# A fused model block on one core: one expert word less ahead of ScalarE's first scaling, and three small weight products moved

## The chip, the core and the metric

The kernel runs on one core of a Trainium2 chip. The core has TensorE (PE in the profile; its weight loads are PEld), VectorE (DVE), ScalarE (ACT), GpSimd (POOL) and SyncE (SP), and 16 DMA engines which the queues of SP and of ScalarE feed. The metric is the device time of one launch in microseconds.

## What is computed

A tensor x of 32 batches by 32 positions by 128 channels goes through four residual stages:

```python
x = x + _L0_cond_ref(x, zX, zY, zR, 1, 1)       # second differences in both directions + growth term
x = x + (einsum('bnh,boh->bno', x, W[subject]) + b[subject][:, None])   # one 128x128 matrix of 8 per batch
hidden_i  = einsum('bsd,fd->bsf', x, wi)
hidden_i += ALPHA * einsum('bsr,fr->bsf', einsum('bsd,rd->bsr', x, common_wi_a), common_wi_b)
hidden_i += _expert_lora(x, expert_ids, experts_wi_a, experts_wi_b)
hidden_o  = einsum('bsf,df->bsd', relu(hidden_i), wo)
hidden_o += ALPHA * einsum('bsr,dr->bsd', einsum('bsf,rf->bsr', hidden_i, common_wo_a), common_wo_b)
hidden_o += _expert_lora(hidden_i, expert_ids, experts_wo_a, experts_wo_b)
x = x + hidden_o
x = x + attention-weighted pooling over the 32 positions (tanh, scores, masked softmax)
```

ALPHA is 2. The subject of each batch (one of 8) also names its expert.

## The kernel before

Channels lie on the partitions, tokens along the rows. The 1024 tokens are cut into three parts of 256, 256 and 512 tokens (`PARTS`, part 0, 1 and 2); the hidden layer has four blocks of 128 units (K = 4). Every engine has an order written out by hand, with semaphore waits between engines; nothing is scheduled by a planner. The order of calls at the end of each engine's block is the order in which it works.

What matters at the start of the program:

- **DMA.** SP issues the loads one after another: x of part 0 (`x_t`), `second`, `common`, `w_subject`, `x_next` (x of part 1 and the identity), `w_in`, `b_in`, `late` (part 2), `w_out`, `pool_in`. ScalarE issues `first`.
- **Expert words.** DVE packs the subjects of eight batches into one integer word, four words in all (`words`). An engine that copies a subject's matrix from `wsub` into `wb` needs the word of that batch in a register: `load_words(engine, w0, w1)` (the load's line is 212) reads words w0 to w1-1, and `gather(b0, b1)` makes the copies (line 336). Batches 5, 6, 7, 13, 14 and 15 are copied by POOL from its own registers, the others by ScalarE: 0 to 4 need word 0, 8 to 12 need word 1, 16 to 31 need words 2 and 3. Ahead of `gather(0, 8)` ScalarE loads words 0 and 1, and behind it words 2 and 3.
- **The common corrections.** The common low-rank products are folded into the weights. ScalarE scales `common_wi_a` by ALPHA into `twice` (line 399). PE multiplies it with `common_wi_b` into `PS_WI` (line 1011, four products), and adds the base weights `w_in` by products with the identity (`add_base`, line 779). ScalarE casts the sum to `wih` (line 353); DVE makes the rest `wil`. `common_out(k)` (line 773) is the same for the output weights: four products of 128x128 into `PS_WO`, read by DVE much later (`sum_wo`, after `wo_done`).
- **The first part's way.** `second_difference` (line 767) gives PE's share of stage one. `subject_rows(0)` (line 792) multiplies x1 by `wb` for eight batches; ScalarE copies the result to `y` (`copy_rows`, line 341); PE turns it (`turn_rows`, line 801); DVE adds into `x2h` (line 517). Then `high_products(0)` (line 854) needs `x2h` and `wih`.

PE's order before, from the first products on: the bias product (line 1007), line 1011, `common_out(0)`, `common_out(1)`, `second_difference(1)`, `subject_rows(0)`, `add_base(0, 1, 2)`, `turn_rows(0)`, `add_base(3)` (which releases the cast to `wih`), `common_out(2)`, `common_out(3)`, `high_products(0)`, `subject_rows(1)` and so on.

Of the kernel before, what the change touches and what calls it, by code (L numbers as in the profile page):

```python
# [68 lines left out]
def program(nc, first, x_t, second, x_next, late, w_subject, common, w_in, b_in, w_out, pool_in, out):  # L69
    with ExitStack() as ctx:  # L70
# [118 lines left out]
        def tokens(i):  # L189
            return slice(P * PARTS[i][0], P * (PARTS[i][0] + PARTS[i][1]))  # L190
# [18 lines left out]
        def load_words(engine, w0, w1):  # L209

            engine.wait_ge(s["words_ready"], 1)
            return nc.values_load_multi_w_load_instructions(  # L212
                words[0:1, w0:w1], engines=(engine.engine,), min_val=0, max_val=(E ** WORD - 1) * D)[1]
# [116 lines left out]
        def _(act):  # L330
            def gather(b0, b1):

                for b in range(b0, b1):
                    if b not in HELPED:
                        at = place(act, word[b // WORD], b)
                        act.copy(wb[:, b], wsub[:, bass.ds(at, D)]).then_inc(s["wb_ready"], 1)  # L336

            def copy_rows(i):
                act.wait_ge(s["rows_done"], i + 1)
                gs = groups(i)  # L340
                act.copy(y[:, gs], PS_ROWS[i][:, 0:P * PARTS[i][1]].rearrange("p (g d) -> p g d", d=D))\  # L341
                    .then_inc(s["rows_ready"], 1)
# [12 lines left out]
            def split_low(i):  # L355
                act.wait_ge(s["low_ready"], i + 1)
                act.copy(lowh[:, tokens(i)], low[:, tokens(i)]).then_inc(s["lowh_ready"], 1)  # L357
# [36 lines left out]
            act.dma_start(first_sb[:], first).then_inc(s["d_first"], 16)  # L394
            act.wait_ge(s["warm_ready"], 1)
            act.activation(warmed[:], warm[:], ACT.Tanh)
            word = dict(enumerate(load_words(act, 0, 2)))
            act.wait_ge(s["d_common"], 16)
            act.activation(twice[:], com[:, COMMON["wi_a"]], ACT.Copy, scale=ALPHA).then_inc(s["twice_ready"], 1)
            act.wait_ge(s["bias_done"], 1)  # L400
            act.copy(bias[:], PS_BIAS[:, 0:B]).then_inc(s["bias_ready"], 1)
            act.wait_ge(s["d_wsub"], 16)
            gather(0, 8)
            word |= dict(enumerate(load_words(act, 2, 4), 2))
            copy_rows(0)
            gather(8, 11)
            split_wi(0)
# [2 lines left out]
            copy_rows(1)  # L410
            act.wait_ge(s["d_bin"], 16)
            act.copy(b1h[:], bin_[:]).then_inc(s["b1h_ready"], 1)
            split_low(0)
            act.wait_ge(s["d_wout"], 16)
            act.copy(a2h[:], wout[:, W_OUT["a"]]).then_inc(s["a2h_ready"], 1)
# [326 lines left out]
        def _(pe):  # L742
# [27 lines left out]
            def common_out(k):  # L770

                wo_a = com[:, COMMON["wo_a"]]
                return pe.matmul(PS_WO[:, D * k:D * (k + 1)], wo_a[:, P * k:P * (k + 1)], com[:, COMMON["wo_b"]],
                                 start=True, stop=True)

            def add_base(*ks):
                for k in ks:
                    cols = slice(P * k, P * (k + 1))
                    last = pe.matmul(PS_WI[:, cols], ident, win[:, W_IN["base"]][:, cols], start=False, stop=k == K - 1)  # L779
                return last  # L780
# [16 lines left out]
            def turn_rows(i):  # L797
                g0, n = PARTS[i]
                pe.wait_ge(s["rows_ready"], i + 1)
                for g in range(n):  # L800
                    last = pe.transpose(PS_Y[i][:, P * g:P * (g + 1)], y[:, g0 + g], ident)  # L801
                last.then_inc(s["y_done"], 1)
# [36 lines left out]
            def low_block():  # L839
                pe.wait_ge(s["x2l_ready"], 3)  # L840
                o, wh, _, _, vl, _, _ = base(2, 0)
                pe.matmul(o, wh, vl, start=False, stop=False)
# [5 lines left out]
            def high_products(i):  # L848

                pe.wait_ge(s["x2h_ready"], i + 1)  # L850
                for k in range(K):
                    o, wh, _, vh, _, start, _ = base(i, k)
                    pe.wait_ge(s["wih_ready"], k // 2 + 1)
                    pe.matmul(o, wh, vh, start=start, stop=False)  # L854

            def rest_products(i):

                for k in range(K):
                    o, _, wl, vh, _, _, _ = base(i, k)
                    pe.wait_ge(s["wil_ready"], k // 2 + 1)  # L860
                    pe.matmul(o, wl, vh, start=False, stop=False)  # L861
# [149 lines left out]
                pe.matmul(PS_WI[:, cols], twice[:], com[:, COMMON["wi_b"]][:, cols], start=not cols.start, stop=False)  # L1011
            pe.wait_ge(s["across_ready"], 1)
            common_out(0)
            common_out(1)
            pe.wait_ge(s["d_x1"], 16)
            second_difference(1)
            pe.wait_ge(s["x1_ready"], 1)
# [2 lines left out]
            add_base(0, 1, 2)  # L1020
            turn_rows(0)
            add_base(3).then_inc(s["wi_done"], 1)
            common_out(2)
            common_out(3).then_inc(s["wo_done"], 1)
            high_products(0)
# [155 lines left out]
```

## Time and profile before

| | before |
|---|---|
| median of 3 runs | 50.69 us (50.46, 50.69, 52.41) |
| the profiled execution's own time | 50.56 us |
| its span in the profile | 48.7 us |
| PE busy | 43.8 us (90%) |
| DVE busy | 33.0 us (68%) |
| ACT busy | 23.5 us (48%) |
| POOL busy | 18.5 us (38%) |
| granted TensorE clock, mean | 0.992 |

The page divides the span in 40 slices of 1.2 us. PE's row reads 3997499999999999999999999999999999989600: full but for the start, a hole in the fifth slice (4.9 to 6.1 us), and the end. The chain of work that ended last is 79% PE.

PE carries out a product of float32 operands as two MATMUL instructions, so four products of line 1011 appear in the trace as eight; products of the split operands (`x2h`, `wih` and the like) are one each. The chain of waits gives a PE piece the time from the end of what came before it to its own end.

### The profile page before, as it was taken

What the parts mean: (1) busy time and instruction counts of PE and PEld (TensorE: products, weight loads), DVE (VectorE), ACT (ScalarE), POOL (GpSimd) and SP (SyncE); (2) the same over time, 40 slices, a digit from 0 to 9 for tenths busy, and PEclk for the clock granted to TensorE, in tenths of its full rate; (3) what the DMA queues carried; (4) which work ended last, traced back from release to release, by engine and by line L of the source; (5) the groups of instructions that cost most, each with busy time, mean ns of one, the idle gap of its engine ahead of it and who ended that gap; (6) DMA issues with size and microseconds to landing.
All of it is one profiled execution on the core that took longest, in us unless ns stands there. A gap on an engine that the chain in (4) does not pass through costs nothing.

```text
span 48.7 us, 1194 instructions
## 1 busy us (share of the span) xinstructions
PE 43.8 (90%) x388; PEld 37.3 (76%) x388; DVE 33.0 (68%) x89; ACT 23.5 (48%) x76; POOL 18.5 (38%) x37
## 2 busy tenths in 40 slices
PE   3997499999999999999999999999999999989600
PEld 3996397977999988786785787688899989959400
DVE  2339999399669599999829999392954460666610
ACT  0910363783469979980406422475592011556600
POOL 5219359935980900801999940000003300050000
PEclk9999999999999999999999999999999999999996
DMA  0396999941000000000000000000000000000091
GB/s 0 99 226 210 366 356 379 409 150 28 0 0 0 0 0 0 0 0 0 7 7 0 0 0 0 0 13 0 0 0 0 0 0 0 0 0 13 0 363 67
DMA packets 1910, 3.28 MB, mean 67 GB/s; under 512 B 224, under 2 KB 1120, under 8 KB 1904
## 3 DMA queue, kind: packets, MB, share of 16 engines
q1 hardware_dynamic: 1616, 2.99, 18.2%
q10 hardware_dynamic: 288, 0.22, 1.3%
q8 instruction: 3, 0.05, 0.5%
q14 instruction: 3, 0.02, 0.1%
HBM read 2.69 MB, written 0.52 MB: 66 GB/s over the span
## 4 chain that ended last, share of the span: by engine, by line
PE 79%; DMA 5%; DVE 4%; ACTq 2%; issue 1%; ACT 1%; DVEq 1%
PE bank L746 15%; PE bank L747 14%; PE bank L754 12%; DMA x_sb<-x_t 5%; PE bank L792 4%; PE bank L996 3%; PE bank L767 3%; PE bank L812 3%; PE bank L854 2%; PE bank L1011 2%; PE bank L867 2%; PE bank L779 2%; ACTq L212 2%; PE bank L964 2%; PE bank L801 2%; PE bank L861 2%
## 5 line engine op out<-in xcount | busy, mean ns | idle before, releaser
L565 DVE SCALAR_TENSOR_TENSOR hl<-bank,hh 128x512 fp32r<-128x512 f32 x8 | 5.3, 686 | 2.2 <-ACT hh L361 2.2
L361 ACT ACTIVATE hh<-bank 128x512 fp32r<-128x512 f32 x8 | 4.8, 600 | 3.2 <-PE bank L754 3.0
L336 ACT COPY wb<-wsub 128x128 f32 x26 | 6.0, 300 | 0.5 <-DMA wsub<-w_subject 0.5
L269 POOL TENSOR_TENSOR part<-e,rden 128x128 f32<-128x128 f32 (+1 forms) x2 | 0.7, 346 | 13.6 <-DVE rden L625 13.6
L759 PE MATMUL bank<-const-float32-0.0 128*128 128x128 f32 x16 | 3.5, 397 | 0.8 <-PEq L1172 0.8
L746 PE MATMUL bank<-hh,woh 128*128 128x256 f32 (+1 forms) x12 | 4.0, 336 | 0.0
L746 PE MATMUL bank<-hh,a2h 128*128 128x256 f32 (+1 forms) x12 | 4.0, 333 | 0.0
L759 PEld LDWEIGHTS bank<-const-float32-0.0 128*128 128x128 f32 x16 | 3.3, 308 | 0.7 <-issue 0.7
L754 PE MATMUL bank<-hl,woh 128*128 128x256 f32 (+1 forms) x12 | 3.8, 320 | 0.0
L747 PE MATMUL bank<-hh,wol 128*128 128x256 f32 (+1 forms) x12 | 3.8, 319 | 0.0
L747 PE MATMUL bank<-hh,a2l 128*128 128x256 f32 (+1 forms) x12 | 3.8, 318 | 0.0
L253 POOL TENSOR_TENSOR rest<-centre,grow 128x256 f32<-128x256 f32 (+1 forms) x3 | 2.6, 878 | 2.4 <-DVE along L468 2.3
L746 PE MATMUL bank<-lowh,b1h 128*128 128x512 f32 x8 | 3.3, 414 | 0.0
L341 ACT COPY y<-bank 128x256 f32<-128x256 f32 (+1 forms) x3 | 1.3, 445 | 3.9 <-PE bank L792 3.9
L754 PE MATMUL bank<-lowl,b1h 128*128 128x512 f32 x8 | 3.1, 391 | 0.0
L747 PE MATMUL bank<-lowh,b1l 128*128 128x512 f32 x8 | 3.1, 390 | 0.0
L263 POOL TENSOR_TENSOR x1b<-x,bias 128x256 f32<-128x256 f32 (+1 forms) x2 | 1.7, 832 | 3.3 <-DVE x L505 2.4
L366 ACT ACTIVATE attn<-bank,pin 128x64 f32<-128x64 f32 (+1 forms) x3 | 1.0, 330 | 3.7 <-PE bank L964 3.7
L357 ACT CAST lowh<-low 128x256 fp32r<-128x256 f32 (+1 forms) x3 | 1.4, 477 | 2.7 <-DVE low L549 2.7
L754 PE MATMUL bank<-hl,a2h 128*128 128x256 f32 (+1 forms) x9 | 2.7, 295 | 0.0
L382 ACT ACTIVATE e<-masked,below 128x32 f32<-128x32 f32 x6 | 1.9, 313 | 1.6 <-DVE below L601 1.6
L754 PEld LDWEIGHTS bank<-hl,woh 128*128 128x128 f32 x12 | 2.3, 188 | 0.2
(144 smaller groups left out, 123.6 us busy)
## 6 DMA issues: line engine op xcount, KB each, us to landing
wout<-w_out SPq DMA_DIRECT2D x1, 576.0 KB, 6.7
wsub<-w_subject SPq DMA_DIRECT2D x1, 512.0 KB, 4.1
win<-w_in SPq DMA_DIRECT2D x1, 320.0 KB, 4.3
bin_<-b_in SPq DMA_DIRECT2D x1, 256.0 KB, 5.6
late_sb<-late SPq DMA_DIRECT2D x1, 256.0 KB, 5.8
out<-res SPq DMA_DIRECT2D x1, 256.0 KB, 2.0
x_sb<-x_next SPq DMA_DIRECT2D x1, 192.0 KB, 4.0
pin<-pool_in SPq DMA_DIRECT2D x1, 146.0 KB, 6.6
```

Of the source, the lines that this page charges most:

```text
L253: pool.tensor_tensor(rest[:, bs], over_batch(centre[:, bs]), grow[:, bs], ALU.subtract)\
L263: pool.tensor_tensor(x1b[:, bs], x1[:, bs], over_batch(bias[:, bs]), ALU.add).then_inc(s["x1b_ready"], 1)
L336: act.copy(wb[:, b], wsub[:, bass.ds(at, D)]).then_inc(s["wb_ready"], 1)
L361: act.activation(hh[:, c, k], PS_HID[K * c + k][:], ACT.Relu).then_inc(s["hh_ready"], 1)
L382: act.activation(e[:, g], masked[:, g], ACT.Exp, bias=below[:, g:g + 1], accum_out=esum[:, g:g + 1]).then_inc(s["e_ready"], 1)
L565: dve.scalar_tensor_tensor(out=hl[:, c, k], in0=PS_HID[K * c + k][:], scalar=0.0, in1=f32(hh[:, c, k]), op0=ALU.max, op1=ALU.subtract).the ...
L746: pe.matmul(o, wh, vh, start=start, stop=False)
L747: pe.matmul(o, wl, vh, start=False, stop=False)
L754: return [pe.matmul(o, wh, vl, start=False, stop=stop) for o, wh, wl, vh, vl, start, stop in which]
L759: pe.matmul(PS_WARM[where][:, 0:P], zeros, zeros, start=True, stop=True)
L767: last = pe.matmul(PS_DIFF[i][:, cols], second_sb[:], x[i][:, Q * g:Q * (g + 1)], start=True, stop=True)
L792: last = pe.matmul(PS_ROWS[i][S * q:S * (q + 1), D * g:D * (g + 1)], x1[:, b], wb[:, b], start=True, stop=True)
```

## The change

On ScalarE the first `load_words` takes one word in place of two, the second takes word 1 alone, and a third load of words 2 and 3 stands behind the cast to `b1h`, ahead of the cast to `lowh` (`split_low(0)`). On PE `common_out(1)` moves from behind `common_out(0)` to behind `add_base(3)`, where three of the four `common_out` products now stand together.

```diff
@@ scalar
-            word = dict(enumerate(load_words(act, 0, 2)))
+            word = dict(enumerate(load_words(act, 0, 1)))
             act.wait_ge(s["d_common"], 16)
             act.activation(twice[:], com[:, COMMON["wi_a"]], ACT.Copy, scale=ALPHA).then_inc(s["twice_ready"], 1)
             act.wait_ge(s["bias_done"], 1)
             act.copy(bias[:], PS_BIAS[:, 0:B]).then_inc(s["bias_ready"], 1)
             act.wait_ge(s["d_wsub"], 16)
             gather(0, 8)
-            word |= dict(enumerate(load_words(act, 2, 4), 2))
+            word |= dict(enumerate(load_words(act, 1, 2), 1))
             copy_rows(0)
             gather(8, 11)
             split_wi(0)
@@
             act.wait_ge(s["d_bin"], 16)
             act.copy(b1h[:], bin_[:]).then_inc(s["b1h_ready"], 1)
+            word |= dict(enumerate(load_words(act, 2, 4), 2))
             split_low(0)
@@ tensor
             pe.wait_ge(s["across_ready"], 1)
             common_out(0)
-            common_out(1)
             pe.wait_ge(s["d_x1"], 16)
@@
             add_base(3).then_inc(s["wi_done"], 1)
+            common_out(1)
             common_out(2)
             common_out(3).then_inc(s["wo_done"], 1)
             high_products(0)
```

On ScalarE, at the start of the program, a load of two words is one TENSOR_LOAD and four register instructions (ISA), a load of one word the same TENSOR_LOAD and two:

```order
 L396 ACTIVATE warmed<-warm 128x1
 L212 TENSOR_LOAD words
-L212 ISA x4
+L212 ISA x2
 L399 ACTIVATE twice<-com 128x128
 L401 COPY bias<-bank 128x32
```

Two register instructions fewer stand ahead of `twice`; the load itself stays. Further down on ScalarE, behind the cast to `b1h`, stands the load that is new:

```order
 L341 COPY y<-bank 128x256
 L412 CAST b1h<-bin_ 128x512
+L212 TENSOR_LOAD words
+L212 ISA x4
 L357 CAST lowh<-low 128x256
```

ScalarE now has three TENSOR_LOADs where it had two. On PE, from the products of `twice` (line 1011) to the first hidden products (line 854), before (`bank` is any PSUM buffer, `x_sb` stands for x and for the identity that lies beside it):

```order
L1011 MATMUL bank<-com,twice 128x128 x4
L773 MATMUL bank<-com 128x128 x2
L767 MATMUL bank<-x_sb,second_sb 128x128 x2
L792 MATMUL bank<-wb,x 32x128 x8
L779 MATMUL bank<-win,x_sb 128x128 x3
L801 MATMUL bank<-x_sb,y 128x128 x2
L779 MATMUL bank<-win,x_sb 128x128
L773 MATMUL bank<-com 128x128 x2
L854 MATMUL bank<-x2h,wih 128x256 x4
```

and the same stretch of the changed kernel, whose lines are one higher:

```order
L1012 MATMUL bank<-com,twice 128x128 x4
L774 MATMUL bank<-com 128x128
L768 MATMUL bank<-x_sb,second_sb 128x128 x2
L793 MATMUL bank<-wb,x 32x128 x8
L780 MATMUL bank<-win,x_sb 128x128 x3
L802 MATMUL bank<-x_sb,y 128x128 x2
L780 MATMUL bank<-win,x_sb 128x128
L774 MATMUL bank<-com 128x128 x3
L855 MATMUL bank<-x2h,wih 128x256 x4
```

One product has left the place ahead of `second_difference(1)` and stands ahead of the hidden products.

## Rows read from the trace of the kernel before

**Rows 1.** Windows: length; busy (count) PE, PEld, DVE, ACT, POOL; clock, DMA share, GB/s
```profile
6.01:10.39 4.38, 4.38 (x46) 3.86 (x46) 3.49 (x10) 2.59 (x12) 3.45 (x8) 1.00 0.99 362
...
10.49:42.30 31.81, 31.81 (x242) 26.83 (x243) 23.29 (x57) 16.53 (x53) 11.67 (x16) 1.00 0.01 3
```

**Rows 2.** Chain of waits: start us, us, engine, line, instructions
```profile
4.41 0.69 ACTq L212
...
5.13 0.17 ACTq L212
...
5.39 0.16 ACTq L212
...
5.64 0.32 ACT twice L399
...
6.01 1.16 PE bank L1011 x8
...
9.94 0.45 PE bank L773 x4
10.38 0.11 issue
10.49 0.71 PE bank L854 x4
...
14.26 0.48 PE bank L854 x4
```

**Rows 3.** Line 212 by engine: duration ns min/median/max, first and last start
```profile
L212 ACTq TENSOR_LOAD <-words x2: 507/600/692, 4.4 to 7.4; - x2
...
L212 POOLq TENSOR_LOAD <-words x1: 729/729/729, 4.6 to 4.6; - x1
```

**Rows 4.** Timeline, PE and PEld: start, us, instructions, [idle before]
```profile
5.25 0.30 PEld L1007 LDWEIGHTS bank<-hot,com 128*128 128x128 f32 x2 [0.84 <-DMA com<-common]
...
7.34 0.53 PEld L767 LDWEIGHTS bank<-x_sb,second_sb 128*128 128x128 f32 x4
...
7.99 0.64 PE L792 MATMUL bank<-wb,x 128*32 128x128 f32 x16
...
9.22 0.25 PEld L801 LDWEIGHTS bank<-x_sb,y 128*128 128x128 f32 x2
...
10.46 0.53 PEld L854 LDWEIGHTS bank<-x2h,wih 128*128 128x128 f32 x4 [0.27 <-DVE x2h L517]
```

**Rows 5.** Timeline of SP's queue, then the page's DMA issues (us to landing)
```profile
2.84 0.43 SPq L233 DMA_DIRECT2D x_sb<-x_next  x1
3.32 0.43 SPq L234 DMA_DIRECT2D win<-w_in  x1
...
win<-w_in SPq DMA_DIRECT2D x1, 320.0 KB, 4.3
...
x_sb<-x_next SPq DMA_DIRECT2D x1, 192.0 KB, 4.0
```

**Rows 6.** Timeline, ScalarE
```profile
6.51 1.19 ACT L336 COPY wb<-wsub 128x128 f32 x5 [0.49 <-DMA wsub<-w_subject]
...
8.70 0.37 ACT L341 COPY y<-bank 128x256 f32<-128x256 f32 x1 [0.99 <-PE bank L792]
...
9.97 0.65 ACT L353 CAST wih<-bank 128x256 fp32r<-128x256 f32 x2 [0.31 <-PE bank L779]
...
12.11 0.62 ACT L412 CAST b1h<-bin_ 128x512 fp32r<-128x512 f32 x1
...
13.86 0.41 ACT L357 CAST lowh<-low 128x256 fp32r<-128x256 f32 x1 [1.13 <-DVE low L549]
```

**Rows 7.** Timeline, single cast, VectorE and POOL
```profile
9.97 0.37 ACT L353 CAST wih<-bank 128x256 fp32r<-128x256 f32 x1 [0.31 <-PE bank L779]
...
9.75 0.42 DVE L517 TENSOR_TENSOR x2h<-bank,x1b 128x256 fp32r<-128x256 f32 x1 [0.77 <-PE bank L801]
...
6.63 1.14 POOL L258 COPY wb<-wsub 128x128 f32 x3 [1.30 <-DMA wsub<-w_subject]
```

## The prediction

> **What bounds the kernel now.** I read the windows first. Once the first hidden products start at 10.49 us, PE is busy for 31.81 of 31.81 us, at a granted clock of 1.00 [rows 1]. From 6.01 to 10.39 it is also busy for the whole 4.38 us. Between the two lies a hole of 0.10 us, the only one. So from 6.01 on, PE is the bound, and the kernel gets shorter only if that stream starts earlier or loses its holes.
>
> Then I read the chain of waits for what comes ahead of 6.01 and for the hole. ScalarE's sequencer reads the expert words from 4.41 for 0.69 us, and then works on them: the step of the first word starts at 5.13, that of the second at 5.39, and `twice` starts at 5.64 [rows 2]. PE starts line 1011 at 6.01. So the loading of words stands on the path that sets the end. At 10.38 the chain has 0.11 us of issue ahead of line 854. PE's weight load there starts at 10.46 after 0.27 us idle [rows 4]. The row names DVE's `x2h`, but that was done at 9.75 + 0.42 = 10.17. The first half of `wih` was done at 9.97 + 0.37 = 10.34 [rows 7], and it is the later of the two: the cast releases PE.
>
> Last I read what doesn't move when PE does: the transfers that SP issues, by their issue in the timeline and their time to landing on the page [rows 5].
>
> **Term 1, one word less ahead of `twice`.** The two word steps start 5.39 - 5.13 = 0.26 apart, and `twice` starts 5.64 - 5.39 = 0.25 after the second [rows 2]; without that one `twice` would start at 5.39. The gaps between steps may not all go with it, so I take 0.23, and 5.41. The load instruction itself I leave at 0.69: two words took 507 and 692 ns on ScalarE and 729 on POOL [rows 3], a spread between equal loads that is larger than any saving I could read from them; zero saved is one end, and half of 0.69, which is 0.35, the other. I take zero. `twice` also needs `common`. PE's bias product waits for the same transfer and starts at 5.25 [rows 4], so it is there. Term 1 is 0.23 us: PE starts line 1011 at 5.78.
>
> The Trainium skill (DMA: Bandwidth & Descriptors, Latency and other measured facts) gives a tensor_load a floor of about 600 ns, and these rows agree with a floor, 507 to 729 ns. The skill (Runtime: NRT & Kernel Launch, Instruction fetch mechanics) also has a price of about 200 ns per register for such loads; by that rule, taken as an estimate, the first load would give back 0.2 us more, and by the floor nothing. It is rival B.
>
> **Term 2, `common_out(1)` behind `add_base(3)`.** Two of these products are four instructions and 0.45 us in the chain, so one is 0.225. Its removal lets everything from `second_difference(1)` to `add_base(3)` come 0.23 + 0.225 = 0.455 earlier. It comes back ahead of line 854, so PE's own work is unchanged: the common products end at 5.78 + 4.38 = 10.16, against 10.38. But the cast to `wih`, released by `add_base(3)`, now runs 0.455 earlier: first half done at 10.34 - 0.455 = 9.885, with 10.16 as the time when PE wants it. The products between release and use have grown from two to three, and that closes the hole.
>
> What the hole costs is more than 0.11. Ahead of it PE runs dry, and the group of four line 854 products after it takes 0.71 us in the chain; the same four for part 1, in an unbroken stream, take 0.48 (at 14.26) [rows 2]. So a dry start costs another 0.23. The hole is worth 0.34 in full. Not all of it comes back: the first weight load can start at about 9.93, and from weight load to the end of that product took 10.49 + (0.71 - 3 x 0.12) - 10.46 = 0.38, which puts the first product's end at 10.31 against 10.28 unbroken. The second half of `wih` ends at 9.97 + 0.65 - 0.455 = 10.165 [rows 6]; with the same 0.38 and 0.04 of signalling the third product ends at about 10.59 against 10.31 + 2 x 0.12 = 10.55, and the fourth at 10.71. Before, the group ended at 10.49 + 0.71 = 11.20. Together the two edits give 11.20 - 10.71 = 0.49 us there.
>
> **What of the 0.455 meets something that doesn't move.** (a) `second_difference(1)` needs `x_next`, which lands at 2.84 + 4.0 = 6.84 [rows 5]. Its weight load goes from 7.34 to 6.885 [rows 4]. It fits by some 0.04, the tightest of them. (b) `subject_rows(0)` goes from 7.99 to 7.535. Its fifth batch comes 4/8 of 0.57 later, at about 7.82; ScalarE's fifth copy ends at 6.51 + 1.19 = 7.70 [rows 6]. Its eighth comes at 8.03; POOL's third copy ends at 6.63 + 1.14 = 7.77 [rows 7]. Both fit. (c) `w_in` lands at 3.32 + 4.3 = 7.62, and `add_base` starts after 8.1. (d) The load of word 1, now ahead of `copy_rows(0)`: it starts beside the fifth copy, at 7.4 [rows 3], takes 0.51 + 0.26 and ends near 8.19. `subject_rows(0)` ends 0.455 earlier than the 8.70 at which `y` is copied, so `y` starts at 8.245 and is ready at 8.62; PE wants it at 9.22 - 0.455 = 8.765. It costs nothing. With a load of 0.73 `y` would start at 8.44 and PE would lose about 0.08.
>
> **Term 3, the load of words 2 and 3.** It is issued once `b1h` is, 0.46 to 0.49 earlier than 12.11, at about 11.63; with 0.69 + 2 x 0.26 = 1.21 it ends at 12.84. If it only started after `b1h`'s end it would end at 13.46. `lowh` starts at 13.86 - 0.49 = 13.37, behind 1.13 us of idle in which ScalarE waited for DVE's `low` [rows 6]. That wait is the cover. Cost 0; without the cover up to 1.2 us, on ScalarE, and at the worst start 0.09. The copies that need words 2 and 3 stand behind `lowh`.
>
> **Sum.** Behind 10.49 nothing is left that waits for a transfer, since the DMA share is 0.01 [rows 1]. ScalarE's, DVE's and POOL's work follows from the earlier PE, DVE and ScalarE work and comes 0.455 to 0.49 earlier too. So the whole 0.49 reaches the end. 0.23 (word) + 0.26 (what the fuller cover gives back of 0.34) = 0.49. Against the profiled execution, 50.56 - 0.49 = 50.07 us, with the span at 48.70 - 0.49 = 48.21. That execution is 0.13 below the median of the three, whose basis would give 50.20. I take 50.1, close to the profiled execution, since one of the three runs lies far above the other two.
>
> **Rivals.**
>
> A. *Only the visible hole counts.* If the 0.23 by which the two line 854 groups differ belongs to something else (the data, or the shared banks), the gain is 0.23 + 0.11 = 0.34, and the time 50.22, or 50.35 on the median. For it: one group in each state is all the evidence. Against it: the shapes are the same.
>
> B. *A load of one word is shorter.* Then `twice` starts with `common`, at about 5.25: term 1 is 0.39. PE would ask for `x_next` at 7.34 - 0.39 - 0.225 = 6.73 and stand until 6.86. The front gains 0.48 and not 0.615, and the end 0.49 + 0.025 = 0.52: 50.04. The price of the load hardly shows in the time.
>
> C. *PE stands at `second_difference(1)` for `x_next`.* The margin is 0.04. With a later landing each 0.1 us costs 0.1, down to the case where the front gains nothing: the common products then end at 10.38 + 0.225 = 10.61, the fourth line 854 product at 10.61 + 0.48 = 11.09, and 0.11 us remains. Time 50.1 to 50.45, or to 50.58 on the median.
>
> D. *Slower: the load of word 1 holds up `copy_rows(0)`.* Everything behind hangs on `y`: the turn, `x2h`, `add_base(3)` and the cast. It turns the sign once PE turns `y` 0.11 us later than before, at 9.33, so that three common products then end at 10.38 + 0.11 + 0.225 = 10.72. `y` would have to start at about 8.9, 0.65 later than I expect. So the load must take 0.51 + 0.7 = 1.2 us. The three rows lie between 0.51 and 0.73. With a load of 1.5 us the time is 50.56 + 0.3 = 50.9.
>
> **How the numbers follow.** The forecast 0.60 (49.95 to 50.25), A 0.12, B 0.12, C 0.11, D 0.03; 0.02 for what I haven't named. The range goes from 49.85, below B by the noise between the two lower runs, to 50.6, C's worst on the median: it leaves out D and little else. About 2%, 1 us, is what a measurement of this kernel can tell from no change. To be faster by that, it would have to lose 1 us, twice what any case gives: 0.02. Slower by over 2% needs D at more than its worst: 0.02. The same: 0.96. No case of the opposite sign holds much of the chance.
>
> **What would show it.** `twice` at 5.41 and line 1012 at 5.78 (5.25 and 5.62 under B). Line 768 for part 1 without idle ahead of its weight load (C: a wait for `x_next`). `y` copied at 8.2 to 8.3. Line 855 without an issue piece, its group at under 0.55 us (A: the hole gone but the group still 0.6 or more), ending near 10.7. `lowh` still waiting for DVE, behind a load that has ended. The span at 48.2. I would be wrong if the gain at line 855 shrank again on its way to the end: that would be a wait behind 10.49 that the present trace hides, on an engine whose work did not move with PE.

## The result

| | before | after |
|---|---|---|
| median | 50.69 us (22 runs, 50.46 to 52.62) | 50.45 us (22 runs, 49.89 to 52.29) |
| ratio, 95% interval | | 0.994 (0.992 to 0.996) |
| the profiled execution's own time | 50.56 us | 50.40 us |
| its span | 48.7 us | 48.5 us |
| PE busy | 43.8 us (90%) | 44.4 us (92%) |
| end of the last result instruction on DVE | 46.20 | 45.78 |

The changed kernel is faster by 0.6%, about 0.3 us; I had forecast 0.49. By the 2% that a measurement can tell from no change it is the same. Some executions of either kernel take about 52 us (those profiled in e1, e2 and e10 did, and in them PE's products stay 0.21 us apart, as at 1.2 GHz, until past 9 us); the ratios leave them out, and for the first stretch the argument takes nothing from those three profiles.

The profile after looks as the forecast wanted it at the start, and further than that. The chain of waits of the changed kernel (start us, us, what), which answers [rows 2]:

```profile
5.28 0.23 PE bank L1008 x2
...
5.52 1.16 PE bank L1012 x8
...
9.31 0.67 PE bank L774 x6
9.98 0.64 PE bank L855 x4
10.62 0.10 issue
10.72 0.64 PE bank L793 x16
```

PE's stream starts at 5.52, not at 5.78, and there is no issue piece ahead of line 855. Instead of 0.11 + 0.71 us the hidden products take 0.64. They end at 10.62, where they ended at 11.20. But a new hole stands behind them, 0.10 us ahead of line 793, and what follows it takes 0.64 us where it took 0.57 before. From there on the stream is 0.41 earlier than before and stays so: the last result instruction ends 46.20 - 45.78 = 0.42 earlier. The span is only 0.2 shorter. The stores of the result took about 0.1 us longer to land in this execution (the first 2.3 us in place of 2.0); for the other 0.1 behind them I have no row.

Why `twice` came so early is in the rows of line 212 (duration ns min/median/max, first and last start), which answer [rows 3]:

```profile
L212 ACTq TENSOR_LOAD <-words x3: 284/487/489, 4.4 to 11.4; - x3
```

The timeline of ScalarE has `twice` and the copy of `y` [rows 6]:

```profile
5.16 0.31 ACT L399 ACTIVATE twice<-com 128x128 f32<-128x128 f32 x1 [2.48 <-DMA com<-common]
...
8.07 0.37 ACT L341 COPY y<-bank 128x256 f32<-128x256 f32 x1 [0.55 <-PE bank L793]
```

and the page's DMA issues (us to landing) have the transfers, a little earlier than in [rows 5]:

```profile
win<-w_in SPq DMA_DIRECT2D x1, 320.0 KB, 4.2
...
x_sb<-x_next SPq DMA_DIRECT2D x1, 192.0 KB, 3.8
```

A load of one word is 0.20 to 0.22 us shorter than one of two, in both places: 0.49 in place of 0.69 for the first, 0.28 in place of 0.51 for the later one. `twice` starts 5.64 - 5.16 = 0.48 earlier. And the new hole is VectorE's (timelines of VectorE and POOL, changed kernel):

```profile
6.77 0.55 DVE L512 TENSOR_TENSOR x1b<-x,bias 128x256 f32<-128x256 f32 x1
7.24 0.49 DVE L458 TENSOR_TENSOR near<-x_sb 128x240 f32<-128x240 f32 x1
7.65 0.59 DVE L463 TENSOR_SCALAR near<-x_sb 128x16 f32<-128x16 f32 x1
...
9.07 0.42 DVE L481 TENSOR_TENSOR sums<-along,across 128x256 f32<-128x256 f32 x1
9.41 0.42 DVE L518 TENSOR_TENSOR x2h<-bank,x1b 128x256 fp32r<-128x256 f32 x1
9.75 0.41 DVE L486 SCALAR_TENSOR_TENSOR react<-rest,x_sb 128x256 f32<-128x256 f32 x1
10.20 0.43 DVE L492 TENSOR_TENSOR x<-sums,react 128x256 f32<-128x256 f32 x1
```

```profile
7.44 0.77 POOL L247 TENSOR_TENSOR grow<-x_sb,first_sb 128x256 f32<-128x256 f32 x1
```

VectorE has no idle left between 6.2 and 10.6; ahead of `x2h` it had 0.77 us [rows 7]. x1 of part 1 is done at 10.63, and PE's second subject rows start at 10.72. Line 463 is worth a look: 128x16 elements took 0.59 us (0.27 before), and it ended at 8.24, just when POOL's `grow`, begun at 7.44, had ended (8.21).

VectorE was also late before it came there. Timelines of PE and VectorE, the kernel before and then the changed one:

```profile
3.75 0.63 PE L767 MATMUL bank<-x_sb,second_sb 128*128 128x128 f32 x4
...
6.01 0.42 DVE L491 TENSOR_TENSOR x<-sums,react 128x256 f32<-128x256 f32 x1
```

```profile
3.88 1.06 PE L768 MATMUL bank<-x_sb,second_sb 128*128 128x128 f32 x4
...
4.98 0.42 DVE L475 TENSOR_TENSOR across<-bank,first_sb 128x256 f32<-128x256 f32 x1 [0.19 <-PE bank L768]
...
6.24 0.43 DVE L492 TENSOR_TENSOR x<-sums,react 128x256 f32<-128x256 f32 x1
```

The products of part 0's second difference, which the change does not touch, took 1.06 us in place of 0.63 in this execution, VectorE stood for them, and the last sum of part 0's x1 began 0.23 later than before. VectorE's timeline in e9 (below) has the 0.59 without the late start:

```profile
5.99 0.42 DVE L492 TENSOR_TENSOR x<-sums,react 128x256 f32<-128x256 f32 x1
...
7.41 0.59 DVE L463 TENSOR_SCALAR near<-x_sb 128x16 f32<-128x16 f32 x1
...
9.99 0.42 DVE L492 TENSOR_TENSOR x<-sums,react 128x256 f32<-128x256 f32 x1
```

There x1 of part 1 was done at 10.41, and PE had no hole. The late start alone would have made none either: an estimate is 10.63 - (0.59 - 0.27) = 10.31, ahead of the 10.62 at which PE wanted it. It took both.

### The profile page after: what moved, and what is told of

Its sections match the earlier page's. It is cut to its first block, busy times and chain, and to the rows that moved or that the text cites. A ratio compares the mean times of both kernels' runs of the same rounds, so it can differ in the third digit from the quotient of the medians.

```text
span 48.5 us, 1195 instructions
## 1 busy us (share of the span) xinstructions
PE 44.4 (92%) x388; PEld 38.0 (78%) x388; DVE 33.4 (69%) x89; ACT 23.6 (49%) x76; POOL 18.9 (39%) x37
## 4 chain that ended last, share of the span: by engine, by line
PE 90%; DVE 2%; issue 1%; ACT 1%; DVEq 1%
PE bank L747 15%; PE bank L748 14%; PE bank L755 12%; PE bank L760 8%; PE bank L793 5%; PE bank L768 5%; PE bank L997 4%; PE bank L813 3%; PE bank L1012 2%; PE bank L855 2%; PE bank L868 2%; PE bank L780 2%; PE bank L965 2%; PE bank L862 2%; PE bank L802 2%; PE bank L950 2%
## 5 line engine op out<-in xcount | busy, mean ns | idle before, releaser
L258 POOL COPY wb<-wsub 128x128 f32 x6 | 2.2, 405 | 1.2 <-DMA wsub<-w_subject 1.2
```

The lines of the kernel that those rows point to most:

```text
L258: pool.tensor_copy(wb[:, b], wsub[:, bass.ds(at, D)]).then_inc(s["wb_helped"], 1)
```

## The experiments

Every run is compared with runs of the kernel before on the same chip; e1 to e4 shared one, e5 to e8 another, e9 to e12 a third.

### e1: the word loads alone

```diff
-            word = dict(enumerate(load_words(act, 0, 2)))
+            word = dict(enumerate(load_words(act, 0, 1)))
...
-            word |= dict(enumerate(load_words(act, 2, 4), 2))
+            word |= dict(enumerate(load_words(act, 1, 2), 1))
...
+            word |= dict(enumerate(load_words(act, 2, 4), 2))
             split_low(0)
```

> Only ScalarE's word loads are split (one word ahead of twice, one behind the first copies, two behind b1h); PE's order is that of before. My theory: the load of one word is about 0.2 us shorter than that of two (0.49 against 0.69), so with the word step gone twice starts about 0.45 us earlier, at 5.2, held only by the transfer of common; PE's stream from line 1011 on moves by that and keeps its dry start at line 854. Gain 0.3 to 0.45 us in the profile's PE stream, ratio about 0.993. Rival 1 (VectorE's chain to x1 of part 1 binds): gain stops at 0.3. Rival 2 (TensorE's clock: a stream that starts earlier has more of its first products at 1.2 GHz): the time gains little in executions whose clock rises late.

Ratio 1.0002 (0.997 to 1.003). Neither 0.3 nor 0.45 us came out; by the interval at most 0.15.

### e2: the product alone

```diff
             common_out(0)
-            common_out(1)
...
             add_base(3).then_inc(s["wi_done"], 1)
+            common_out(1)
             common_out(2)
```

> Only common_out(1) is moved; the word loads are those of before. My theory: twice stays at 5.64, the hole ahead of line 854 (0.11 us, and with the dry start 0.34) closes nearly whole, so the fourth line 854 product ends 0.25 us earlier than before: ratio about 0.995. Rival A (only the visible hole counts): 0.11 us, ratio 0.998. Rival 1 (VectorE's chain): as mine, since it moves by 0.23 only, and VectorE had 0.77 us idle there.

Ratio 0.997 (0.994 to 1.0003), about 0.14 us. It holds both my 0.25 and rival A's 0.11. Rival A is told apart by the profiles instead: in the changed kernel's (e3, e6, e8, e9 below) the group of line 854 products takes 0.59 to 0.60 us without a hole ahead of it, against 0.11 + 0.71 in all three of the kernel before. That is 0.22 us, twice the visible hole. The two single edits show the same side by side (chains of waits of e1, which has the order of before on PE, and of e2):

```profile
12.31 0.11 issue
12.42 0.71 PE bank L855 x4
```

```profile
12.23 0.59 PE bank L854 x4
```

So the move of the product alone closes the hole.

### e3: the changed kernel once more

> The changed kernel itself once more, for a second profile and for times on the same chip as the others: ratio 0.994. My theory: the sum of the two single edits is larger than what both bring together, since VectorE's chain to x1 of part 1 ends last when both are in; PE waits for x1 ahead of its second subject rows by about 0.1 us or more. Rival 2 (clock): the two add up in an execution whose clock rises before 4 us, and the loss shows as products 0.21 us apart in place of 0.11 after 5 us.

Ratio 0.998 (0.996 to 1.001) on this chip, against 0.994 in the first series. The single edits gave 0.000 and 0.003 there, so the two together are no less than their sum, and the sum is small; the 0.994 that I expected lies outside the interval. Nor did PE wait for VectorE: its second subject rows followed the line 855 group at 11.02 at once. What was lost is seen in the chain of waits of this execution:

```profile
5.64 1.56 PE bank L1012 x8
...
8.44 0.87 PE bank L780 x6
...
10.42 0.60 PE bank L855 x4
```

`twice` was early again (5.11), but the eight instructions of line 1012 took 1.56 us in place of 1.16. In the timeline the first of them stand 0.21 us apart, as PE's warm-up products do that run ahead of them, and the later ones 0.11, although the clock column reads 1.00 throughout. By this spacing, and against the column, the products ran at the level of 1.2 GHz until about 6.3 us, and at 2.4 GHz after it. The same change of spacing came at 3.5 to 4.0 us in the three profiles of the kernel before (the first, e5 and e7) and at 4.1 to 6.3 in the eight of the changed kernel and its variants (the first, e3, e4, e6, e8, e9, e11, e12). Nothing that PE executes ahead of 4 us differs between them. It may be chance; that the change has no part in it is not shown.

### e4: VectorE's expert instruction later

```diff
             add_x1(0)
-            dve.tensor_scalar(expert[:], subjects, first_sb[:, FIRST["expert"]], ALPHA, ALU.is_equal,
-                              ALU.mult).then_inc(s["expert_ready"], 1)
...
             split_wi(1)
+            dve.tensor_scalar(expert[:], subjects, first_sb[:, FIRST["expert"]], ALPHA, ALU.is_equal,
+                              ALU.mult).then_inc(s["expert_ready"], 1)
             high_x2(1)
...
+            dve.wait_ge(s["expert_ready"], 1)
             pick_low(0)
```

> The changed kernel with VectorE's expert instruction (0.2 us) moved out of the chain ahead of x1 of part 1, to behind the first add_x2. My theory (VectorE's chain is what the changed kernel waits for at the second subject rows): x1 of part 1 comes 0.2 us earlier, PE's wait there goes, 0.1 to 0.17 us faster than the changed kernel, ratio to before 0.991. Rival 2 (clock): no gain over the changed kernel, ratio 0.994.

(The instruction stood behind the second `split_wi`, a little further on than the expectation says.) Ratio 1.011 (1.007 to 1.014): slower than both kernels. The timeline of VectorE, then of POOL and of PE:

```profile
12.07 0.98 DVE L674 TENSOR_SCALAR expert<-first_sb 128x32 f32<-128x32 int32 x1
...
12.97 0.41 DVE L518 TENSOR_TENSOR x2h<-bank,x1b 128x256 fp32r<-128x256 f32 x1
```

```profile
11.96 1.05 POOL L247 TENSOR_TENSOR grow<-late_sb,first_sb 128x512 f32<-128x512 f32 x1 [0.44 <-DVE x2l L539]
```

```profile
8.42 0.94 PE L781 MATMUL bank<-win,x_sb 128*128 128x128 f32 x6 [0.18 <-DMA win<-w_in]
```

An instruction of 0.23 to 0.27 us took 0.98 in its new place and ended with POOL's `grow` (13.01), and `x2h` of part 1 came behind it. It is line 463 once more, larger. The Trainium skill (SBUF — State Buffer, SBUF: two separate sides) says that VectorE and GpSimd take a shared port pair as an exclusive lock, for whole instructions, when the VectorE one runs in a two-port mode or has two inputs in SBUF (the latter only against a GpSimd instruction that reads SBUF, as `grow` does); both traces agree (0.59 and 0.98 us, each ending within 0.04 us of POOL's). The second thing in these rows is that PE waited for `w_in`, which landed at 8.38. So e4 doesn't decide between my theory and the rival: PE came to its second subject rows later, and the new place of the instruction cost more than the old one.

### e5: the kernel before once more

> The kernel before itself, for a second profile on the chip of the others and as a comparison of a kernel with itself: ratio 1.000. Clock theory (an execution's TensorE goes over from 1.2 to 2.4 GHz at a time that has nothing to do with the kernel, anywhere from 3.5 to 6.5 us, or at 9.3 in the executions that take 52 us): the rise may lie elsewhere than the 3.5 us of the first profile; if it lies ahead of 6.0, where PE's stream starts, this kernel loses nothing. Transfer theory (w_in lands at 7.6 in some executions and at 8.4 in others): w_in by 8.5, just before PE wants it.

Ratio 1.002 (0.9995 to 1.0045), which shows how far a comparison of equals can stray. `w_in` landed at 3.32 + 5.0 = 8.32, 0.7 us later than in the first profile, and PE asked for it at 8.41: it lost nothing. The stretch is that of the first profile, 0.15 earlier as a whole because x landed earlier:

```profile
5.86 1.16 PE bank L1011 x8
...
8.48 0.86 PE bank L779 x6
...
10.24 0.11 issue
10.34 0.71 PE bank L854 x4
```

### e6 and e7: VectorE relieved, in the changed kernel and in the kernel before

```diff
-                dve.wait_ge(s["near_ready"], 2 * (i + 1))
-                dve.tensor_tensor(along[:, bs], near[:, bs], over_batch(zY[:, bs]), ALU.mult)\
+                dve.wait_ge(s["near_ready"], 2 if i < 2 else 4)
+                dve.tensor_tensor(along[:, bs], x[i] if i == 1 else near[:, bs], over_batch(zY[:, bs]), ALU.mult)\
...
-            inner_neighbours(1)
-            outer_neighbours(1)
```

> The changed kernel without VectorE's two neighbour sums of part 1 (scaled x stands in for them): 0.75 us of VectorE's work is left out ahead of x1 of part 1, and nothing else. VectorE theory (its chain to x1 of part 1 has become the bound at PE's second subject rows): 0.15 to 0.3 us faster than the changed kernel, ratio to before 0.990 to 0.993. Clock and transfer theories: at most 0.05 us faster than the changed kernel, ratio 0.994 to 0.998.

> The same two sums left out of the kernel before. Every theory: nothing, ratio 0.999 to 1.000, since VectorE had idled 0.77 us before x2h there. If it gains as much as the changed kernel does, the gain of that one says nothing on the change.

Changed: 0.997 (0.993 to 1.001). Before: 1.002 (0.999 to 1.006). The changed kernel is no further ahead than e3 or the first series put it, and the 0.990 to 0.993 of the VectorE theory lies just outside the interval, so nothing here says that VectorE holds it in most executions (the changed kernel itself was not run on this chip). In the profiled one VectorE had 0.75 us idle again ahead of `x2h`, and PE was held elsewhere (chain of waits):

```profile
2.84 4.18 DMA x_sb<-x_next
7.02 0.04 issue
7.07 0.71 PE bank L766 x4
```

`x_next` landed at 7.02, and PE's `second_difference(1)` started with it.

### e8: w_in in two transfers

```diff
-            sp.dma_start(win[:], w_in).then_inc(s["d_win"], 16)
+            sp.dma_start(win[:, W_IN["base"]], w_in[:, W_IN["base"]]).then_inc(s["d_win"], 16)
...
+            sp.dma_start(win[:, W_IN["a"]], w_in[:, W_IN["a"]]).then_inc(s["d_win_a"], 16)
             sp.dma_start(late_sb[:], by_batch(late)).then_inc(s["d_late"], 16)
```

with waits for `d_win_a` ahead of `down` and the casts of these columns.

> The changed kernel with w_in issued in two transfers: the 512 base columns (256 KB) at its old place, the 128 expert columns (64 KB), which PE needs 3 us later, behind b_in; the same result. Transfer theory: the base lands 0.1 to 0.2 us earlier; in executions in which PE waited for w_in the time falls by that, ratio to before 0.993 to 0.996. VectorE and clock theories: no change against the changed kernel.

Ratio 0.9955 (0.992 to 0.999), within the expected range but not apart from the changed kernel's own 0.994 and 0.998. The chain of waits:

```profile
3.32 4.79 DMA win<-w_in
8.11 0.04 issue
8.15 0.94 PE bank L783 x6
```

With 64 KB less the transfer landed at 8.11, no earlier than the whole one does: it is on the chain, but not for its size.

### e9, e10, e11: half of w_subject

```diff
-            sp.dma_start(wsub[:], w_subject).then_inc(s["d_wsub"], 16)
+            sp.dma_start(wsub[:, 0:E * D // 2], w_subject[:, 0:E * D // 2]).then_inc(s["d_wsub"], 16)
...
-            return engine.snap((word >> (3 * (b % WORD))) & ((E - 1) * D))
+            return engine.snap((word >> (3 * (b % WORD))) & ((E // 2 - 1) * D))
```

in the changed kernel, in the kernel before, and in the changed kernel with e6's edit.

> The changed kernel with only the first half of w_subject transferred (256 KB in place of 512), and each batch's matrix taken from that half: 256 KB less stand ahead of x_next and w_in, so both land about 0.6 to 0.7 us earlier; nothing else is left out. Transfer theory (in most executions the changed kernel's first stretch is held by x_next or w_in, whose landing varies by 0.4 to 0.9 us from execution to execution): 0.1 to 0.3 us faster than the changed kernel, ratio to before 0.988 to 0.992, and no wait for x_next or w_in in the profile. VectorE and clock theories: no more than 0.05 us, ratio 0.994 to 0.998.

> The same half transfer in the kernel before. Transfer theory: the kernel before is held by its word load, and its transfers land just in time, so it gains 0.05 us or less, ratio 0.999 to 1.000. If it gains as much as the changed kernel, the transfers are no reason for the missing part of the gain.

> The changed kernel with the half transfer of w_subject and without VectorE's two neighbour sums of part 1, so neither transfers nor VectorE hold the first stretch. Transfer and VectorE theories together: the gain I predicted for the change, 0.45 to 0.5 us, comes out, ratio about 0.990; it is 0.05 to 0.15 us faster than with the half transfer alone, since VectorE's chain shows once the transfers are out of the way. Clock theory: it stays at 0.2 to 0.3 us, ratio 0.994 to 0.996, since the products at 1.2 GHz still stand there.

Ratios 0.996 (0.992 to 0.999), 0.999 (0.997 to 1.001) and 0.992 (0.988 to 0.996). The kernel before gains nothing, as every reading wanted. The changed kernel did not gain the 0.1 to 0.3 us of the transfer theory, and the page of e9 says why (issues, us to landing), with the chain of waits of e9 and the timeline of PE in e11 behind it:

```profile
win<-w_in SPq DMA_DIRECT2D x1, 320.0 KB, 4.6
...
x_sb<-x_next SPq DMA_DIRECT2D x1, 192.0 KB, 3.1
```

```profile
3.31 4.65 DMA win<-w_in
...
8.00 0.94 PE bank L780 x6
...
10.05 0.60 PE bank L855 x4
```

```profile
8.54 0.94 PE L778 MATMUL bank<-win,x_sb 128*128 128x128 f32 x6 [0.54 <-DMA win<-w_in]
```

`x_next` came 0.7 us or more earlier in e9 (2.84 + 3.1 = 5.94), but `w_in` didn't: it landed at 7.96 in e9 and at 8.50 in e11, with 256 KB less ahead of it. PE stood for it in both. Half of my theory fell: that `w_in` ends the wait is shown for these two executions, that its landing follows the bytes ahead of it is not. In e11 the ratio is the lowest of all and in keeping with the 0.990 that I had expected with all three holders out of the way, but `w_in` was not out of the way in the profiled execution (at 50.60 us one of the longest of e11, whose median is 50.40), and its interval meets that of e9; so it settles nothing.

### e12: words 1 to 3 in one load

```diff
-            word |= dict(enumerate(load_words(act, 1, 2), 1))
+            word |= dict(enumerate(load_words(act, 1, 4), 1))
             copy_rows(0)
...
-            word |= dict(enumerate(load_words(act, 2, 4), 2))
             split_low(0)
```

> The changed kernel with words 1, 2 and 3 loaded at once ahead of copy_rows(0), in place of word 1 there and words 2 and 3 behind b1h. By the rows (0.28 us for one word, 0.51 for two, then 0.26 a word) the load of three ends about 0.75 us later than that of one, y is copied at 8.5 to 8.7 in place of 8.1 to 8.3, and PE stands at turn_rows(0) by 0.1 to 0.4 us: ratio to before 0.998 to 1.002, that is, the place of the third load is worth most of the gain. Rival (a load has one price, whatever the number of words): 0.52 later, y at 8.4, a wait of 0.1 at most, ratio 0.996.

Ratio 1.002 (0.999 to 1.005): the gain is gone. Line 212, then the timeline of ScalarE and of PE:

```profile
L212 ACTq TENSOR_LOAD <-words x2: 482/598/714, 4.4 to 7.6; - x2
```

```profile
9.03 0.37 ACT L341 COPY y<-bank 128x256 f32<-128x256 f32 x1 [1.17 <-PE bank L792]
```

```profile
9.46 0.44 PE L801 MATMUL bank<-x_sb,y 128*128 128x128 f32 x2 [0.24 <-ACT y L341]
```

Three words took 0.71 us after 0.28 for one and 0.51 for two: 0.20 to 0.22 for each further word, besides 0.23 for its step. `y` was copied at 9.03, later than the 8.5 to 8.7 that I expected, and PE stood at `turn_rows(0)`. This is the mechanism of my rival D, and the size is in keeping with its arithmetic (nothing gained once PE turns `y` at 9.33; here it did at 9.46).

## Why the prediction was right, and where it missed

The class and the range came out: 50.45 lies within 49.85 to 50.6. The point, 50.1, and the band to which I gave 0.60, 49.95 to 50.25, did not: the gain was 0.3 us of 0.49. That it came so near is in part luck, since two misses work against each other: the first term was too small by half, and more of it was lost on the way than I allowed for.

**Term 1, 0.23 for one word less: mis-sized, it measured 0.48.** I left the load at 0.69 whatever the number of words. It is rival B's case: in every kernel with a load of one word it took 0.48 to 0.49 at this place, so 0.20 came on top of the 0.25 of the step. (The other 0.03 is no part of the change: x landed 0.05 earlier in this execution, and the words with it.) That I read the spread of 0.51 and 0.69 as noise was the error: these were two places, each of which repeats within 0.01 in all profiles. The price per register that I quoted from the Trainium skill (Runtime: NRT & Kernel Launch, Instruction fetch mechanics), about 200 ns, agrees with the 0.20 to 0.22 measured. The floor of about 600 ns doesn't (0.28), and my 507 was below it already.

**Term 2, the closed hole: right, and with the dry start in it.** 0.11 + 0.71 became 0.59 to 0.64, 0.18 to 0.23 us in the chain of the profiles, against 0.26 forecast. The group did not come under the 0.55 that I had named as the sign, and by its length alone (0.6 or more) rival A could be claimed; but A gives 0.11, and the gain is nearer twice that.

**Term 3 and the load of word 1: right.** `y` was copied at 8.07, as PE let it. The load behind `b1h` ended at 12.4, 1.0 us ahead of `lowh`, which waited for VectorE as before. e12 shows what its place is worth.

**"Behind 10.49 nothing is left": right in all of these profiles but the one that I compared with.** From the end of the line 854 group to the end of the last result instruction it takes the same time, except there:

| execution | PE's stream starts | w_in lands | add_base starts | 854 group ends | last result ends | difference |
|---|---|---|---|---|---|---|
| before | 6.01 | 7.6 | 8.63 | 11.20 | 46.20 | 35.00 |
| before (e5) | 5.86 | 8.3 | 8.48 | 11.05 | 46.05 | 35.00 |
| before, e7 | 5.90 | 8.0 | 8.53 | 11.10 | 46.09 | 34.99 |
| changed | 5.52 | 7.5 | 8.00 | 10.62 | 45.78 | 35.16 |
| changed (e3) | 5.64 | 7.8 | 8.44 | 11.02 | 45.98 | 34.96 |
| changed, e6 | 5.40 | 7.8 | 8.35 | 10.92 | 45.91 | 34.99 |
| changed, e8 | 5.48 | 8.1 | 8.15 | 10.79 | 45.78 | 34.99 |
| changed, e9 | 5.55 | 8.0 | 8.00 | 10.65 | 45.63 | 34.98 |

(The columns are pieces of each chain of waits, but for PE's start in e6, e8 and e9, which is from the timeline; the landings are issue plus time to landing.) e11 and e12 give 34.97 too. The exception is the changed kernel's first profile, with the wait for x1 of part 1. There the gain of 0.58 at line 855 shrank to 0.41, which is what I had named as the sign of being wrong. The step behind it is that DVE's work comes 0.455 to 0.49 earlier too: x1 of part 1 was done at 10.63 in place of 10.96, 0.33 earlier.

**"What of the 0.455 meets something that doesn't move": this step failed.** I took the landings of one execution, `w_in` at 7.62 and `x_next` at 6.84, for fixed, and called only the second tight. Over the profiles here `w_in` landed between 7.5 and 8.5. The kernel before asks for it at 8.4 to 8.6 and never waited; the changed one asks at about 7.9 when nothing has held it, and in five of its variants' profiles (e4, e8, e9, e11, and e12 for a moment) it stood on the transfer. In the two profiles of the changed kernel itself it did not (7.5 and 7.8), so how often it does is not known. The word load had been the later of two, and behind it now stands a transfer that was almost as late. The same holds, by chance of the execution, for `x_next` (e6), for the products at 1.2 GHz (e3: 0.40 us), and for VectorE, which slow products of part 0 and POOL's lock together made late (the first profile). Rival C had the right form; it named the transfer with the small margin in one execution, and not the one with the large spread.

What stays open: which share of the lost part (0.2 us of the forecast, 0.4 of the 0.7 that both terms measured) belongs to which of the four; e1's whole gain is missing with no profile that shows where; and why `w_in` lands where it does, since neither its own size nor 256 KB less ahead of it moved it. The groups e1 to e4, e5 to e8 and e9 to e12 were each on a chip of their own, so ratios of different groups (0.998 of e3 beside 0.9955 of e8, say) may differ by that too.

## What to carry to other kernels

When you shorten the chain ahead of the bound engine, the slack to everything that doesn't move is what you can gain; take that slack from the latest landing over several profiles, never from one. Count a dry start of PE with the hole before it: here a visible 0.11 us was worth about 0.2. And move a short VectorE instruction only after looking at what POOL does at its new place.

## What I had not expected of the hardware

- A TENSOR_LOAD into registers costs 0.20 to 0.22 us for each further word: 0.49 and 0.69 for one and two at the start of the program, 0.28, 0.51 and 0.71 for one, two and three later on.
- The transfer of 320 KB issued at 3.32 landed after 4.2 to 5.1 us, from one execution to the next, after 4.6 and 5.2 with 256 KB less ahead of it, and after 4.8 when it was 256 KB itself.
- PE's products of float32 go from 0.21 to 0.11 us apart between about 3.5 us (the kernel before, first profile) and 6.3 us (e3) with the same warm-up ahead of them, and the clock column, 1.00 all the while, doesn't show it.
- A VectorE instruction over 128x32 elements took 0.98 us in place of 0.23 beside a POOL instruction of 1.05.
